# Where the low-rank products of gate and up stand, and when their results are taken up

## The diff under test

The low-rank products of a chunk move from the ends of its two sums to one place, between the down products and the up products. They are issued one behind the other, gate's on rows 0 to 31 of the tile and up's on rows 32 to 63: gate's ends gate's sum (its sum is started by the first product of x2T), up's starts up's sum, which now ends with the last product of x2T. Relu waits for gate's low-rank product. The product h no longer waits for a semaphore of the sum itself; it waits for the count of weight tiles that PE has used. The relus of the third to sixth chunk come two or three stages later, the products h of the same chunks one or two stages earlier, and three of their four copies one stage earlier.

```diff
-        gate_ready = [EARLY * STEPS + n for n in (4, 11, 17, 26, 35, 43)]
-        ready = [EARLY * STEPS + n for n in (7, 14, 23, 32, 42, 48)]
-        turned = [EARLY * STEPS + n for n in (8, 17, 26, 35, 43, 50)]
+        gate_ready = [EARLY * STEPS + n for n in (4, 11, 20, 29, 38, 45)]
+        ready = [EARLY * STEPS + n for n in (7, 14, 22, 31, 40, 47)]
+        turned = [EARLY * STEPS + n for n in (8, 17, 25, 35, 42, 49)]
...
                 if m == 0:
                     wait(pe, relu_done, c)
                 else:
-                    wait(pe, h_copied, c)
+                    low_rank(c)
...
-                    last = nc.tensor.matmul(to, x2T[:, kt], tile[:, k * wide:(k + 1) * wide], start=kt == 0, stop=False)
+                    last = nc.tensor.matmul(to, x2T[:, kt], tile[:, k * wide:(k + 1) * wide], start=kt == 0 and m == 0,
+                                            stop=kt == KT - 1 and m == 1)
...
-                rows = slice(m * RP, (m + 1) * RP)
-                if c == 0 and m == 0:
+
+            def low_rank(c):
+                wait(pe, h_copied, c)
+                if c == 0:
                     pe.wait_ge(t_copied, 1)
                     pe.wait_ge(lb_landed, 16)
-                nc.tensor.matmul(to, tT[rows], lb[rows, c * BANK:c * BANK + wide], start=False, stop=True
-                                 ).then_inc(gu_done, 1)
+                for m in range(2):
+                    rows = slice(m * RP, (m + 1) * RP)
+                    last = nc.tensor.matmul(gu_bank(c, m), tT[rows], lb[rows, c * BANK:c * BANK + CHUNKS[c]],
+                                            start=m == 1, stop=m == 0)
+                    if m == 0:
+                        last.then_inc(gate_done, 1)
...
-                act.wait_ge(gu_done, 2 * c + 1)
+                act.wait_ge(gate_done, c + 1)
...
-                dve.wait_ge(gu_done, 2 * c + 2)
+                dve.wait_ge(deq.weight_used, (first_tile + [first_down])[c + 1])
```

## The program it belongs to

```python
w  = NF4[codes].reshape(o, i // 64, 64) * absmax[:, :, None]   # Wg, Wu: 2752 x 1024, Wd: 1024 x 2752
y1 = x1 @ Wg + x1 @ g_lora_a @ g_lora_b
y2 = x1 @ Wu + x1 @ u_lora_a @ u_lora_b
x3 = relu(y1) * y2
y3 = x3 @ Wd + x3 @ d_lora_a @ d_lora_b
```

## The kernel as it stood

| | before |
|---|---|
| median of 3 runs | 437.1 us (435.85 to 449.58) |
| profiled execution: its time | 436.53 us |
| profiled execution: its span | 434.3 us |
| PE busy in the span | 354.5 us (82%) |
| DVE busy | 320.2 us (74%) |
| ACT busy | 294.8 us (68%) |
| mean granted clock of TensorE | 0.935 |
| 24 low-rank passes of gate and up (two for each matmul) | 272.8 to 404.9 us |

### One profiled run, no edit

One profiled execution on the slowest core, in us unless ns is written; L12 is line 12 of the kernel. 1 busy time (PEld: TensorE's weight loads), 2 busy tenths in 40 slices (PEclk: granted clock), 3 DMA queues, 4 the chain that ended last, 5 costly groups with the idle time before them and its releaser, 6 DMA issues. The chain is left out here.

```text
span 434.3 us, 3750 instructions; the slowest of 8 cores (427.5 to 434.3 us)
## 1 busy us (share of the span) xinstructions
PE 354.5 (82%) x1094; PEld 175.6 (40%) x1094; DVE 320.2 (74%) x387; ACT 294.8 (68%) x348; POOL 184.2 (42%) x106
## 2 busy tenths in 40 slices
PE   1899399979999957977599159969998997859793
PEld 0345354564444314534354024323443343345461
DVE  0438758896666769799990879798878888788834
ACT  1556338665878848687790327999898998999800
POOL 1032207223434638665830143564456544564420
PEclk9999699989999996999989687999999999978897
DMA  7999996799755679555664719799568464461001
GB/s 231 304 333 294 308 294 193 155 298 305 206 193 191 217 202 275 214 176 199 204 211 166 209 38 274 220 265 332 200 202 273 143 204 150 138 193 53 0 2 48
DMA packets 26644, 88.07 MB, mean 203 GB/s; under 512 B 3712, under 2 KB 4864, under 8 KB 26560
## 3 DMA queue, kind: packets, MB, share of 16 engines
q1 hardware_dynamic: 25472, 83.64, 62.6%
q10 hardware_dynamic: 1152, 4.19, 2.9%
HBM read 76.29 MB, written 8.91 MB: 196 GB/s over the span
## 5 line engine op out<-in xcount | busy, mean ns | idle before, releaser
L225 POOL TENSOR_TENSOR ring<-ring,scale_rows 128x1024 f32<-128x1024 f32 x65 | 152.9, 2375 | 202.7 <-DVE ring L199 171.3
L199 DVE SCALAR_TENSOR_TENSOR ring<-terms,ring 128x1024 f32<-128x1024 f32 x132 | 158.2, 1220 | 47.2 <-ACT terms L183 47.0
L183 ACT ACTIVATE terms<-code 128x1024 f32<-128x1024 int32 x132 | 134.4, 1020 | 35.7 <-DVE ring L199 33.3
L199 DVE SCALAR_TENSOR_TENSOR ring<-terms,code 128x1024 f32<-128x1024 f32 x66 | 78.5, 1216 | 21.5 <-ACT terms L183 21.1
L1003 PE MATMUL gu<-ring,x2T 128*128 128x512 f32 (+1 forms) x192 | 82.4, 583 | 3.7 <-POOL ring L225 1.9
L167 ACT ACTIVATE ring<-code 128x1024 f32<-128x1024 int32 x66 | 68.9, 1043 | 17.4 <-DMA code<-in_codes 17.4
L183 ACT ACTIVATE terms<-ring 128x1024 f32<-128x1024 f32 x66 | 66.4, 1021 | 14.5 <-DVE ring L199 14.2
L393 PE MATMUL qkv_acc<-x_all,w_qkv_slots 128*128 128x512 f32 x128 | 57.6, 611 | 10.0 <-DMA w_qkv_slots<-in_w_qkv 10.0
L1003 PEld LDWEIGHTS gu<-ring,x2T 128*128 128x128 f32 x192 | 37.3, 199 | 47.1 <-issue 41.2
L395 PE MATMUL qkv_acc<-w_qkv_slots,x_all 128*128 128x512 f32 x96 | 41.9, 592 | 0.0
L393 PEld LDWEIGHTS qkv_acc<-x_all,w_qkv_slots 128*128 128x128 f32 x128 | 24.9, 197 | 41.1 <-issue 30.1
(11 more groups left out here) (115 smaller groups left out, 323.3 us busy)
## 6 DMA issues: line engine op xcount, KB each, us to landing
code<-in_codes SPq DMA_DIRECT2D x58, 512.0 KB, 6.2
w_qkv_slots<-in_w_qkv SPq DMA_DIRECT2D x18, 512.0 KB, 9.4
spill<-ring SPq DMA_DIRECT2D x16, 512.0 KB, 7.7
late<-spill SPq DMA_DIRECT2D x16, 512.0 KB, 9.0
scale_rows<-in_scales SPq DMA_DIRECT2D x12, 512.0 KB, 8.6
ctx_raw<-in_ctx SPq DMA_DIRECT2D x8, 512.0 KB, 4.7
wo_slots<-in_w_o SPq DMA_DIRECT2D x8, 512.0 KB, 5.3
code<-in_codes ACTq DMA_DIRECT2D x8, 512.0 KB, 5.4
```

The source lines that it names most:

```text
L183: self.nc.scalar.activation(self.terms[:, p % 2], source, ACT.Prelu, scale=slope, bias=offset, alpha=below).then_inc(self.term_ready, 1)
L199: self.nc.vector.scalar_tensor_tensor(out=acc, in0=self.terms[:, p % 2], scalar=limit, in1=summand, op0=cut, op1=ALU.add).then_inc(self.st ...
L225: self.nc.gpsimd.tensor_tensor(acc, acc, rows, ALU.mult).then_inc(self.weight_ready, 1)
```

## Forecast, written ahead of the run

ACT and DVE, unpacking weights, were taken to set the pace, PE only at the end; 2.4 us from placing the last h, PE savings counted as nothing, against 436.5 gave 434.1 us, between 431.5 and 436.6.

## Timing with the edit

The kernel now needs 0.59% less time.

The changed kernel takes 0.994 of the time of the kernel before (0.9941, 95% interval 0.9912 to 0.997): it is faster by about 2.6 us of 437, well within 2%. The plain medians of 23 runs each say the opposite, 445.49 us against 440.57, because 12 of the 23 runs of the changed kernel, in which some cores ran at a lower granted clock, took 445.49 us or more and 11 of the 23 of before 448.65 us or more, and with 12 of 23 the median falls among those; the ratio leaves them out. The lowest times are 432.81 and 435.85 us.

The account below looks back on a forecast made before the run.

Parts of the forecast that it names:

- the base of the range: Whole kernel: the gain of 2.4 us, 3 at most, was set against 436.5 us for the profiled execution.
- The placing of the last h: End of kernel: last h moves ahead of a 2.46 us DVE pair, runs at about 406.2; gain 2.4 us.
- The parting of relu and copy: Four chunks where relu and copy shared a stage: parting them may hide a few tenths in ACT's gaps.
- The tail, from the last h to the first sum into the output: Behind the last h: the whole tail moves up by 2.4 us; the weights don't hold it.
- its strongest rival: Around last h: PE idles some 6 us, runs slow longer, costing some 4 us; kernel 438 us; no separate chance given.
- The paired low-rank products: PE's six chunks: overlapping pairs save at most some 6 us of PE time, counted as nothing since PE waits for h.
- No new wait for the later relus: ACT's relus, up to three stages later: their low-rank products should be done 4 to 10 us earlier, so no new wait.

## Looking back

### Why the prediction was right in its sum and wrong in its terms and its median

**The main cause of the measured outcome** is the new place of relu, h and copy in the fixed list of ACT and DVE, and not the low-rank products issued side by side. Here h is the product of relu(gate) and up that DVE makes for a chunk of columns, and the copy brings the transposed h out of PSUM. With the three lists of stages alone changed, the last h stood at 139.7 us of the last phase, as in the whole change, against 144.5 before, and DVE's last operation ended at 162.8, against 162.95 and 165.6; the kernel took 0.9949 of the time before, the whole change 0.9941. Of the 4.7 us by which that h came earlier, the fall of PE's clock took 2.1 back.

**The forecast of 434.1 us, 2.4 less than before.** The ratio of 0.9941 is 2.6 us, and the lowest time was 432.81. But the median of all the runs, 445.49 us, lies outside the range of 431.5 to 436.6. The step that failed there is the base of the range: it was drawn around the profiled execution of before, 436.5 us, as if the median of the runs were sure to lie near it. Yet one of the three times of before on record was 449.58 us; in the end 11 of 23 runs of before took 448.65 us or more, and 12 of 23 of the changed kernel 445.49 or more. Both kernels have such runs; why they are so many, no run here shows.

**The placing of the last h, counted as 2.4 us.** Right, and nearly exact: with only the last h moved ahead of the two DVE sums that it followed (and its copy one stage up), it started at 142.1 instead of 144.5, and 2.3 us reached the end.

**The parting of relu and copy, counted as "a few tenths" in ACT's gaps.** This is a term that was mis-sized. The loop in which ACT and DVE unpack the weights became 2.4 us shorter ahead of the last h (it stands at 142.1 with only the last h moved, at 139.7 with all three lists). The relus alone, moved to stages of their own, gave 1.3 us. The other 1.1 us came with the moved h and copies of the chunks before, which the prediction did not price at all. Two weight tiles are unpacked together in three stages, a duo. In the loop of before, h stood behind the last stage of a duo (core 2):

```profile
326.52 2.46 DVE L199 SCALAR_TENSOR_TENSOR ring<-terms,code 128x1024 f32<-128x1024 f32 x2
328.90 2.41 DVE L199 SCALAR_TENSOR_TENSOR ring<-terms,ring 128x1024 f32<-128x1024 f32 x2
331.97 1.22 DVE L199 SCALAR_TENSOR_TENSOR ring<-terms,ring 128x1024 f32<-128x1024 f32 x1 [0.66 <-ACT terms L183]
333.86 1.23 DVE L199 SCALAR_TENSOR_TENSOR ring<-terms,ring 128x1024 f32<-128x1024 f32 x1 [0.67 <-ACT terms L183]
335.00 0.68 DVE L1117 TENSOR_TENSOR h<-h,gu 128x512 f32<-128x512 f32 x1
335.60 2.35 DVE L199 SCALAR_TENSOR_TENSOR ring<-terms,code 128x1024 f32<-128x1024 f32 x2
```

From 326.52 to 335.60 the duo lasts 9.08 us. After the change the same h stands one stage earlier, in the middle of the duo (core 0):

```profile
332.16 2.36 DVE L199 SCALAR_TENSOR_TENSOR ring<-terms,code 128x1024 f32<-128x1024 f32 x2 [0.30 <-ACT terms L183]
334.48 2.36 DVE L199 SCALAR_TENSOR_TENSOR ring<-terms,ring 128x1024 f32<-128x1024 f32 x2
336.75 0.68 DVE L1124 TENSOR_TENSOR h<-h,gu 128x512 f32<-128x512 f32 x1
337.50 1.23 DVE L199 SCALAR_TENSOR_TENSOR ring<-terms,ring 128x1024 f32<-128x1024 f32 x1
339.39 1.22 DVE L199 SCALAR_TENSOR_TENSOR ring<-terms,ring 128x1024 f32<-128x1024 f32 x1 [0.67 <-ACT terms L183]
340.53 2.46 DVE L199 SCALAR_TENSOR_TENSOR ring<-terms,code 128x1024 f32<-128x1024 f32 x2
```

Here the duo lasts 8.37 us, as one that holds no h, relu or copy (8.37): h fills the 0.66 us in which DVE waited for ACT's term anyway, and costs nothing within the duo. The duos behind tell the rest, in the kernel with three lists changed against that with the relus alone moved (core 4). Where the copy kept its stage, the duo behind such an h is 0.1 us longer (8.76 against 8.65). Where the copy too went one stage earlier, into the middle of its duo, it is 0.3 longer (8.96 against 8.65). So the moved h gave the gain, and that copy took some of it back. The rows for this were at hand, 24.4 us of DVE's waits for ACT; they were read as proof that PE isn't the limit, and not asked for where in a duo they lie.

**The tail, from the last h to the first sum into the output, counted as moving up unchanged.** Wrong by 2.1 us. The prediction named as its strongest rival that PE would idle some 6 us ahead of the last h and run slower behind it, and that was the right mechanism: PE idled for 6.21 us. It was priced at 4 us and given as the unlikely side; it happened on all 8 cores and cost 2.1. The tail took 16.6 us at the median; with useless products added that kept PE busy while it waited it took 14.49, and the four passes behind h 1.88 us instead of 3.62. Before, after 1.4 to 2.5 us of idling, two of the eight cores had it already, with tails of 16.0 and 16.2 us against 14.48; the prediction took the slow passes of one of those two cores for those of all. The Trainium skill says in "TensorE: Matmul & The Clock Gate", Part 1, that the default state is throttled and activity releases it; this case agrees, with 0.50 at 410 to 414 us behind 6.2 idle us and 1.00 throughout once those were filled.

**The paired low-rank products, counted as nothing.** Right. They do overlap (four passes in 1.13 us, two took 1.12), and PE is busy 7.3 us less in the whole profile, but PE was never what ACT and DVE waited for, and with these products left at the ends of their sums the phase ended no later. The Trainium skill tells of such concurrency of products in distinct row groups in "TensorE: Matmul & The Clock Gate", Part 3; the rows agree for two groups of 32.

**No new wait for the later relus.** Right: no wait of ACT in the phase ends with a low-rank product.

So two terms were off by 2.4 and 2.1 us in opposite senses, and the sum came out within 0.3 us of the measured gain by their cancelling. That is luck.

### What to carry to other kernels

When two engines run a fixed list in lockstep, look for where in the period each one waits, and put the odd operations there: the same 0.68 us product cost 0.6 to 0.7 us at one stage and about 0.1 at the stage before. When work for PE is removed or its input comes earlier, look at how long PE idles ahead of the stretch where it is the limit: the idle time costs nothing itself, but the clock it lets fall does, here 2.1 us. Useless products filled it here; that work already due later would do the same is likely, but no run tried it. For a program on 8 cores whose arrival at a phase scatters by 10 us, compare the phase from its own start on each core; the spans alone said the changed kernel was slower.

### What the runs showed of the hardware

- What a short idle time of PE cost was not the same on each core. In the kernel before, core 0 made the four next passes in 1.88 us behind 2.45 us of idling, its clock still at 1.00; core 2 took 3.24 us behind 2.21. Of the 8 cores, idle for 1.36 to 2.45 us, two were slow. With the relus alone moved, idle for 0.71 to 2.24 us, none was. Behind 6.21 us all cores were slow, and by different amounts (tails of 16.2 to 17.2 us).

```profile
403.79 0.50 PE L1025 MATMUL gu<-ident,h 128*128 128x128 f32 x2 [2.45 <-DVE h L1117]
404.13 1.88 PE L1034 MATMUL y_acc<-ring,hT 128*128 128x512 f32 x4
```

- From the start of the phase the cores repeat to within about 0.1 us up to the last h, in every kernel run here. Behind it they scatter by 1.0 us in the changed kernel, and not at all (14.49 us on each of 8 cores) where PE's clock stayed at 1.00 and PE was ready ahead of h. With only the last h moved PE came up to 0.9 us late instead, and the tails scatter from 14.5 to 15.4 us though the four passes behind h took 1.88 us on every core.
